# Cross-attention and FP4 FFN in one kernel: where the first FFN tiles, the weight lots and the last outputs stand in the queues

## The diff under test

The x chain of tiles 0 to 3 (FFN steps -4 to -1) is cut into pieces that stand in slots of attention steps 13, 14 and 15. Its squares and transposes use the halves of bank `TB` in place of `SQ` and `XP`. Weight lots 0 to 4 stand in slots 11 to 15 of step 14, lots 5 to 13 in nine slots of step 15. Attention's step 16 (the last values, the last two outputs) is placed inside FFN step 0; on GpSimd the last two additions to `X` follow FFN step 0. `G` and `U` swap banks. Gate and up products of step 0 wait for the last exps. With `EARLY = 0`, lot 0 waits for the last `QP` and for all maxima.

```diff
 def ffn_steps(eng, body):
-    steps(eng, body, 0, 5, (TILES - 10) // 2, 2, TILES + 3, TILES)
+    steps(eng, body, 1, 5, (TILES - 10) // 2, 2, TILES + 3, TILES)
...
-        G = bank(SC[0])[:, 0:FH]
-        U = bank(SC[1])[:, 0:FH]
-        hmax = bank(SC[1])[:, FH:FH + FI // BLK]
+        G = bank(SC[1])[:, 0:FH]
+        U = bank(SC[0])[:, 0:FH]
+        hmax = bank(SC[0])[:, FH:FH + FI // BLK]
...
+        XSQ_FIRST, XP_FIRST = TB.bitcast(int32)[:, 0:D], TB[:, D:2 * D]
...
+        EARLY = 0
+        lot_at = {(B - 2, 11 + n): n for n in range(5)}
+        lot_at.update({(B - 1, s): 5 + n for n, s in enumerate((0, 1, 3, 4, 6, 8, 9, 11, 13))})
...
 GpSimd, attention_step
+                if st.first == B - 3:
+                    ffn_step(Step(-4, TILES, 2))
...
+                if B - 3 <= st.first < B:
+                    ffn_step(Step(st.first - B, TILES, 2))
...
-            steps(pool, attention_step, -LEAD, 2, 2, RING, B - 1, B)
-            for t in (-4, -3):
-                ffn_step(Step(t, TILES, 2))
-            attention_step(Step(B - 1, B, RING))
-            for t in (-2, -1):
-                ffn_step(Step(t, TILES, 2))
+            steps(pool, attention_step, -LEAD, 2, 2, RING, B, B)
             attention_step(Step(B, B, RING))
-            attention_step(Step(B + 1, B, RING))
             pool.wait_ge(sc_ready, B * H + 1)
             for r in range(2):
                 nc.gpsimd.memset(HQ[r][:, FI:], 0.0).then_inc(zeroed, 1)
+            ffn_step(Step(0, TILES, 2))
+            attention_step(Step(B + 1, B, RING))
             ffn_steps(pool, ffn_step)
...
 ScalarE
-                        if st.first == B - 1 and HG * g + j < LOTS:
-                            weights_out(HG * g + j)
+                        x_pieces(st, HG * g + j)
+                        if (st.first, HG * g + j) in lot_at:
+                            weights_out(lot_at[st.first, HG * g + j])
+
+            def x_pieces(st, slot):
+                if st.first == B - 3:
+                    if slot == 5:
+                        x_normal(Step(-3, TILES, 2))
+                if st.first == B - 2:
+                    if slot == 1:
+                        x_normal(Step(-2, TILES, 2))
+                    if slot == 3:
+                        x_square(Step(-2, TILES, 2))
+                if st.first == B - 1:
+                    if slot == 1:
+                        x_normal(Step(-1, TILES, 2))
+                    if slot == 4:
+                        x_high(Step(-1, TILES, 2))
+                    if slot == 7:
+                        x_low(Step(-1, TILES, 2))
+                    if slot == 9:
+                        x_square(Step(-1, TILES, 2))
...
 ScalarE, ffn_step
                 if st.has(0):
                     silu(st, 0)
+                if st.first == 0:
+                    evacuate(Step(B, B, RING), -1, 1)
...
 VectorE
+            def x_pieces(st, slot):
+                if st.first == B - 3:
+                    if slot == 1:
+                        x_front(Step(-4, TILES, 2))
+                    if slot == 8:
+                        x_front(Step(-3, TILES, 2))
+                    if slot == 9:
+                        x_inverse(Step(-3, TILES, 2))
+                if st.first == B - 2:
+                    if slot == 3:
+                        x_front(Step(-2, TILES, 2))
+                    if slot == 4:
+                        x_inverse(Step(-2, TILES, 2))
+                    if slot == 6:
+                        x_round(Step(-2, TILES, 2))
+                if st.first == B - 1:
+                    if slot == 3:
+                        x_front(Step(-1, TILES, 2))
+                        x_inverse(Step(-1, TILES, 2))
+                    if slot == 10:
+                        x_round(Step(-1, TILES, 2))
...
 VectorE, ffn_step
+                if st.first == 0:
+                    denominators(Step(B, B, RING), 0)
+                    output(Step(B, B, RING), 0)
...
+                if st.first == 0:
+                    denominators(Step(B, B, RING), 1)
+                    output(Step(B, B, RING), 1)
...
 TensorE
                 if n == 0:
+                    pe.wait_ge(q_out, 3 * B)
+                if n == EARLY:
                     pe.wait_ge(mx_done, B * H)
...
+            def x_pieces(st, slot):
+                if st.first == B - 1:
+                    if slot == 2:
+                        x_turn(Step(-1, TILES, 2))
+                    if slot == 7:
+                        x_rest(Step(-1, TILES, 2))
...
 TensorE, inner
+                    if a == 0 and st.first == 0:
+                        pe.wait_ge(exp_done, B * H - 2)
                     pe.wait_ge(silu_done, st.times(0, 2, a))
                 elif a == 0:
+                    if st.first == 0:
+                        pe.wait_ge(exp_done, B * H)
...
 TensorE, ffn_step
                 if st.has(0):
                     inner(st, 0, 0)
+                if st.first == 0:
+                    values(Step(B, B, RING), 0)
                 if st.has(1):
...
+                    x_turn(st)
                 if st.has(0):
                     inner(st, 0, 1)
+                    if st.first == 0:
+                        outputs(Step(B, B, RING), 0)
                     inner(st, 1, 0)
...
                 if st.has(0):
                     inner(st, 1, 1)
+                if st.first == 0:
+                    outputs(Step(B, B, RING), 1)
...
-            for t in (-4, -3):
-                ffn_step(Step(t, TILES, 2))
             attention_step(Step(B - 1, B, RING))
             pe.wait_ge(w_out, LOTS)
-            for t in (-2, -1):
-                ffn_step(Step(t, TILES, 2))
-            attention_step(Step(B, B, RING))
+            ffn_step(Step(0, TILES, 2))
             ffn_steps(pe, ffn_step)
```

More of the change, by code:

```diff
@@ L196, in program @@
         HSQ, XSQ = SQ[:, 0:FI], SQ[:, FI:FI + D]
+        XSQ_FIRST, XP_FIRST = TB.bitcast(int32)[:, 0:D], TB[:, D:2 * D]
         HSQ_END = [G.bitcast(int32), SQ[:, 0:FI - FH]]
-        DP_END, HP_END = bank(SC[1])[:, 0:D], [XP.rearrange("p (b c) -> p b c", c=128), TA.rearrange("p (b c) -> p b c", c=128)]
+        DP_END, HP_END = bank(SC[0])[:, 0:D], [XP.rearrange("p (b c) -> p b c", c=128), TA.rearrange("p (b c) -> p b c", c=128)]
         HP = T[:, :, :].rearrange("p a (b c) -> p (a b) c", c=128)[:, 0:NT, :]
@@ L703, in weights_out, with x_normal, x_high, x_low @@
                 nc.scalar.activation(dst, w_bank(n)[:, 0:dst.shape[1]], ACT.Copy).then_inc(wh_out, 1)
+            def x_normal(st):
+                r = st.slot(3, 2)
+                act.wait_ge(fbias_ready, st.times(3, 1, 1))
+                act.wait_ge(xq_ready, st.times(2, 1))
+                gate(act)
+                nc.scalar.activation(XN[r][:, :], tile(st.item(3)), ACT.Identity, bias=fbias[r][:, 0:1],
+                                     scale=frstd[r][:, 0:1]).then_inc(xn_ready, 1)
+            def x_high(st):
+                r = st.slot(1, 2)
+                act.wait_ge(xp_ready, st.times(1, 1, 1))
+                act.wait_ge(gu_ready, st.times(0, 4))
+                src = XP_FIRST if st.first < 0 else XP
+                nc.scalar.activation(XH[r][:, :, :].rearrange("p k t -> p (k t)"), src, ACT.Copy).then_inc(xh_ready, 1)
+            def x_low(st):
+                act.wait_ge(xsub_ready, st.times(1, 1, 1))
+                src = XP_FIRST if st.first < 0 else XP
+                nc.scalar.activation(XL[st.slot(1, 2)][:, :, :].rearrange("p k t -> p (k t)"), src,
+                                     ACT.Copy).then_inc(xt_ready, 1)
+            def x_square(st):
+                r = st.slot(2, 2)
+                act.wait_ge(xm_ready, st.times(2, 1, 1))
+                if st.has(-1):
+                    act.wait_ge(h_grid, st.times(-1, 1, 1))
+                else:
+                    act.wait_ge(x_grid, st.times(1, 1, 1))
+                if st.first == -2:
+                    act.wait_ge(w_out, EARLY)
+                if st.first == 0:
+                    act.wait_ge(w_out, LOTS)
+                dst = XSQ_FIRST if st.first < 0 else XSQ
+                nc.scalar.activation(dst, XN[r][:, :], ACT.Square, scale=CURVE).then_inc(xsq_ready, 1)
             def silu(st, a):
@@ L740, in ffn_step @@
                 if st.has(3):
[L741 to L746, removed]
+                    x_normal(st)
                 if st.has(0):
                     silu(st, 0)
+                if st.first == 0:
+                    evacuate(Step(B, B, RING), -1, 1)
                 if st.first == TILES:
@@ L757, in ffn_step @@
                 if st.has(1):
[L758 to L761, removed]
+                    x_high(st)
                 if st.has(0):
@@ L769, in ffn_step @@
                 if st.has(1):
-                    act.wait_ge(xsub_ready, st.times(1, 1, 1))
-                    nc.scalar.activation(XL[st.slot(1, 2)][:, :, :].rearrange("p k t -> p (k t)"), XP,
```

(101 more changed lines are left out.)

## What the kernel has to compute

```python
def fp4_quant_dequant(x):                  # blocks of 16 along the last dim
    xb = x.reshape(shape[:-1] + (shape[-1] // 16, 16))
    scale = jnp.maximum(jnp.max(jnp.abs(xb), axis=-1, keepdims=True) / 6.0, 1e-12)
    idx = jnp.searchsorted(_MID, jnp.abs(xb / scale))
    return (_GRID[idx] * jnp.sign(xb / scale) * scale).reshape(shape)

def fp4_linear(x, w):
    return jnp.einsum('bsk,nk->bsn', fp4_quant_dequant(x), fp4_quant_dequant(w))

x = x + xattn(layernorm(x), ctx, ctx)      # softmax(q k / 4) v, 16 heads
z = layernorm(x)
h = silu(fp4_linear(z, w_gate)) * fp4_linear(z, w_up)
x = x + fp4_linear(h, w_down)
```

## Baseline

| what | value |
|---|---|
| median of 3 runs (lowest to highest) | 523.78 us (523.04 to 525.84) |
| profiled execution: its time, its span | 523.07 us, 521.2 us |
| PE busy in the span | 481.7 us (92%) |
| DVE busy | 431.6 us (83%) |
| ACT busy | 372.6 us (71%) |
| GpSimd busy | 327.1 us (63%) |
| granted TensorE clock, mean | 0.984 |

### Its profile

The page is one execution under the profiler, slowest core; times in us unless marked ns, Lnnn a source line. Parts: engine busy times, 40 slices in busy tenths (PEclk is TensorE's granted clock), DMA queues, the critical chain, the costliest instruction groups (busy, mean ns, idle before and its releaser), DMA issues.

```text
span 521.2 us, 13665 instructions
## 1 busy us (share of the span) xinstructions
PE 481.7 (92%) x4022; PEld 382.2 (73%) x4036; DVE 431.6 (83%) x1081; ACT 372.6 (71%) x740; POOL 327.1 (63%) x471
## 2 busy tenths in 40 slices
PE   1889899999999999998858899999999999999996
PEld 0245566656666666655528899999999999999996
DVE  3678899999999999986455898889888998889764
ACT  5568899999999999977863556655665657655653
POOL 7846766767777677644444666676667666666442
PEclk9989999999999999999968999999999999999999
DMA  7785777777767777531000000000000000000000
GB/s 212 220 203 141 191 192 204 202 201 193 197 185 193 190 192 203 159 105 43 0 1 1 13 11 21 20 20 10 20 20 20 10 20 20 20 16 15 22 21 31
DMA packets 50321, 48.97 MB, mean 94 GB/s; under 512 B 4848, under 2 KB 48240, under 8 KB 50288
## 3 DMA queue, kind: packets, MB, share of 16 engines
q1 hardware_dynamic: 50288, 48.58, 33.8%
HBM read 18.94 MB, written 4.19 MB: 44 GB/s over the span
## 4 chain that ended last, share of the span: by engine, by line
PE 82%; DVE 6%; issue 4%; ACT 3%; POOL 2%; DMA 2%; POOLq 0%; DVEq 0%; ACTq 0%; SPq 0%
PE SC L1181 22%; PE PV L1181 12%; PE PV L1131 12%; PE MX L1113 11%; PE SC L1099 10%; PE T L1206 4%; DVE MF L806 4%; PE T L1078 2%; PE T L1211 2%; PE T L1046 2%; DMA QS<-MT 2%; PE SC L1206 1%; PE T L1053 1%; PE SC L1211 1%; PE T L1068 1%
## 5 line engine op out<-in xcount | busy, mean ns | idle before, releaser
L806 DVE TENSOR_REDUCE MF<-MX 128x2 f32<-128x512 f32 x256 | 165.0, 683 | 19.3 <-PE MX L1113 15.3
L636 ACT ACTIVATE P<-SC 128x512 f32<-128x512 f32 x256 | 140.4, 607 | 15.9 <-PE SC L1099 15.9
L1113 PE MATMUL MX<-KS,QS 96*128 96x256 bf16 x512 | 103.6, 286 | 5.4 <-DVE MF L806 3.4
L1099 PE MATMUL SC<-QS,KS 98*128 98x256 bf16 x512 | 98.6, 274 | 3.8 <-issue 2.1
L559 POOL TENSOR_TENSOR HQ<-HN,hscale 128x704 f32<-128x704 f32 x31 | 43.2, 1393 | 60.5 <-DVE HN L937 60.5
L739 ACT ACTIVATE HH<-T 128x768 fp32r<-128x768 f32 x31 | 25.2, 813 | 67.2 <-PE T L1206 67.2
L1131 PE MATMUL PV<-P,VA 128*32 128x256 f32 x1024 | 70.3, 393 | 0.9 <-ACT OT L645 0.9
L1099 PEld LDWEIGHTS SC<-QS,KS 98*128 98x128 bf16 x512 | 44.8, 98 | 33.9 <-ACT P L636 14.0
L1181 PE MATMUL SC<-WH,XH 128*128 128x352 f32 x256 | 68.2, 348 | 0.0
L1113 PEld LDWEIGHTS MX<-KS,QS 96*128 96x128 bf16 x512 | 44.9, 99 | 30.7 <-DVE MF L806 22.1
L1181 PE MATMUL SC<-WH,XL 128*128 128x352 f32 x256 | 62.7, 326 | 0.0
(11 more groups left out here) (138 smaller groups left out, 1023.3 us busy)
## 6 DMA issues: line engine op xcount, KB each, us to landing
KS<-KP SPq DMA_DIRECT2D x96, 128.0 KB, 3.8
QS<-QP SPq DMA_DIRECT2D x96, 128.0 KB, 2.4
QN<-in_x_p SPq DMA_DIRECT2D x16, 256.0 KB, 3.2
KT<-in_ctx_t SPq DMA_DIRECT2D x16, 256.0 KB, 5.0
C<-in_ctx SPq DMA_DIRECT2D x16, 256.0 KB, 3.1
X<-in_x SPq DMA_DIRECT2D x16, 256.0 KB, 5.7
out<-OB SPq DMA_DIRECT2D x32, 128.0 KB, 1.7
W<-in_L_ffn_w_up SPq DMA_DIRECT2D x5, 128.0 KB, 6.0
```

The costliest lines, as they stand in the source:

```text
L636: nc.scalar.activation(P[g % 2][:, j, :, :], SC[h % 3][:, :, :], ACT.Exp, scale=0.25).then_inc(exp_done, 1)
L806: nc.vector.tensor_reduce(MF[st.slot(off, 2)][:, :, h:h + 1], MX[h % 2][:, :, :], AX.X, ALU.max, negate=True).then_inc(mx_done, 1)
L1099: last = nc.tensor.matmul(SC[h % 3][:, k, :], KS[r][0:ROWS, h, k * 128:(k + 1) * 128], QS[r][0:ROWS, h, :], start=True, stop=True)
L1113: last = nc.tensor.matmul(MX[h % 2][:, q, :], QS[r][0:PROD, h, q * 128:(q + 1) * 128], KS[r][0:PROD, h, :], start=True, stop=True)
```

## On the chip

Run time went down by 1.6%.

The changed kernel takes 515.19 us (median of 4 runs, 514.63 to 516.84) against 523.41 us for the kernel before beside it (median of 4, 522.32 to 525.84): a ratio of 0.9843, 95% interval 0.9813 to 0.9873. So the gain is 1.6%, and it is clear of the noise. Its profiled execution took 514.63 us, with a span of 512.8 us. PE is busy 482.8 us, DVE 431.8, ACT 372.2 and GpSimd 326.9, each within 1.1 us of before: no work left the kernel, it was only placed differently.

A forecast was written before the change was run, and what follows sets the result against it. The prediction targeted the passage from attention to the FFN, where PE nearly stops: 10.9 + 2.5 + 1 + 1 - 2.3 - 1.4 - 3 is 8.7, less 0.7 for queue waits, 8.0; 523.8 becomes 515.8 us, range 511.5 to 519.5.

The forecast's parts named there:

- a wait that goes: Before attention step 15: ACT's wait of 1.25 us for fbias disappears, worth about 1 us.
- The first product can start near 263.3, about 10.9 us earlier: Passage to the FFN: with tile 0 quantised inside steps 13 to 15, the first FFN product starts about 10.9 us earlier.
- Step 0 at the full clock, an estimated 2.5 us less: FFN step 0: no longer following an idle PE stretch, it should see the full clock, saving an estimated 2.5 us.
- Outputs inside step 0, 2.3 us, and the additions to X, 1.4: FFN step 0: last P V products and output transposes add 2.3 us; GpSimd's additions ahead of the first HN multiply, 1.4.
- Five of fourteen lots leave step 15, four x pieces replace them: about 1 us less: Attention step 15: five weight lots leave, four x pieces on ACT replace them, saving about 1 us.
- DVE's x work in steps 13 and 14 makes the last maxima slip by about 3: Steps 13 and 14: some 5 us of x work on DVE, with 1.6 idle in 12, delays the last maxima about 3.
- The whole gain is spent by x pieces that stall the queues: Steps 13 to 15: x pieces stall all four queues 2 to 3 us at a time; 525 us; same 0.05, slower 0.04.

## Looking back

### Why the prediction was right, and where it missed

**Main cause.** In the kernel before, the first FFN tile was prepared too late. Its layer norm stood ahead of attention's last full step, but its rounding to the FP4 grid (`XQ`), its transposes and their split stood behind that step, on GpSimd also behind work for the next two tiles, and the last P V products and outputs came after them. All this filled the 10.4 us from the last exp to the first FFN product. In the kernel before, PE's first instruction behind attention's last full step waited 3.31 us for `XQ`:

```profile
267.08 0.66 PE L1206 MATMUL SC<-ident,XQ 128*128 128x128 f32 x2 [3.31 <-POOL XQ L570]
```

The change does the whole preparation (the x chain) in the slots of attention's last three steps, and that carries the rest. The first product now starts when the last exp is about to end (264.13 against 264.24 us), and the kernel went from 523.4 to 515.2 us, ratio 0.9843. With the x chain alone put back it took 524.5 us, ratio 1.0012 to before: the other two edits bring nothing without it. With the x chain's edit alone it took 518.8 us, ratio 0.9896. On top of the x chain, moving five of the weight lots takes the ratio from 0.9896 to 0.9861 (outputs in their old place) or from 0.9893 to 0.9843 (outputs interleaved), 1.8 or 2.6 us. Only the second is borne out by the runs: 517.4 to 520.3 us with the lots alone put back, 514.6 to 516.8 in the changed kernel. What the interleaved outputs add isn't settled: with them alone put back the kernel took 516.2 us, ratio 0.9861 (0.9825 to 0.9898), which overlaps with 0.9843 (0.9813 to 0.9873).

**The total.** Predicted 515.8 us, a gain of 8.0; measured 515.19, a gain of 8.2 by the medians, and 8.6 between the two traces at the first transpose of HQ (the quantised hidden tile), with which steady FFN work begins. The sign and the main mechanism were right. That the sum came so close is in part luck: step 15 gained 3.6 us where I had put 1, and steps 13 and 14 cost 4.0 where I had put 3 and taken 1 back for a wait that goes. The two misses, 2.6 and 2.0 us, nearly cancel.

**"The first product can start near 263.3, about 10.9 us earlier": right in the main.** It starts at 264.13, 10.1 us earlier. The time of 263.3 lay even ahead of the end of the last exp in the kernel before, 263.81, and the product waits for the exps; counted from the last exp the wait fell by 10.5 us.

**"Step 0 at the full clock, an estimated 2.5 us less": about right for this order of the queues, not as a rule.** In the kernel before, the clock was 0.50 up to about 278 us, and the first product and the first transpose of HQ were 15.11 us apart. With the x chain early and the outputs put back ahead of step 0, which then holds the same work on PE, but at clock 1.00, they were 12.92 us apart: 2.2 us. All of it lies in step 0's own products, which run without a gap in both, from 274.20 to 281.86 us before and from 266.77 to 272.26 here, 7.66 against 5.49 us. The last of them, first in the kernel before, then in this one:

```profile
281.27 0.59 PE L1181 MATMUL SC<-WH,XL 128*128 128x352 f32 x2
```

```profile
271.68 0.58 PE L1265 MATMUL SC<-WH,XL 128*128 128x352 f32 x2
```

But with the x chain put back, where I kept PE busy with 32 spare transposes, so that the clock in step 0 was 1.00 and not 0.50, the stretch stayed at 19.05 us (19.02 without them) and the kernel at ratio 1.0013. There ACT's first Silu stood behind the layer norm of a later tile (`XN`), which waited for its bias (`fbias`) from GpSimd. So in these two cases the clock was worth something only where PE's own work set the stretch. The page "TensorE: Matmul & The Clock Gate" of the Trainium skill says in its Part 1 that the throttled state is the default and that activity releases it; the traces agree, as 32 transposes whose results nobody reads held the clock up.

**"Outputs inside step 0, 2.3 us, and the additions to X, 1.4": right, as a sum of 3.7.** With the outputs and the additions both put back ahead of step 0 the stretch from the first product to HQ fell from 16.59 to 12.92 us, 3.67 less. The chain of waits of the changed kernel has the additions on it, 1.41 us. But what they cost by themselves is less clear: put behind FFN step 1, they brought the first HQ 0.7 us forward and not 1.4, and the second 0.55 back, and the kernel took 515.95 us, ratio 0.9837, no change.

**"Five of fourteen lots leave step 15, four x pieces replace them: about 1 us less": the term that missed most.** Step 15 fell by 3.6 us, from 16.88 to 13.25. With the lots put back, and nothing else, it took 17.62 us: the five lots are worth 4.4 us there and the x pieces cost 0.7. I priced ACT's busy time alone. A lot is also a turn from PE to ACT to DVE and back to PE, since the two banks are used in turns, and ACT's idle time in step 15 is 2.8 us with all the lots in it and 0.8 with five of them gone, nearly as much again as the 2.2 us of their copies.

**"DVE's x work in steps 13 and 14 makes the last maxima slip by about 3": the size too low, and half of the reason wrong.** The two steps lengthened by 1.8 and 2.2 us, 4.0 in all. Step 13 is the x work: with the x chain put back it took 13.7 us. Step 14 is the lots: with them put back, and the x work still there, it took 14.2 us, as before the change (14.3). The last maxima did slip, by 2.5 us in all (they end at 243.97 and not at 241.45), 0.7 of it in step 14; but there the x work also replaces the wait of 1.25 us for fbias ahead of step 15, which I had counted apart as "about 1".

**"The whole gain is spent by x pieces that stall the queues": didn't happen.** In step 13 such a stall is seen: PE waits 1.15 us for a maximum on DVE behind the second tile's statistics. The step is 1.8 us longer, or 3.4 where the clock halves after the stall.

### What to carry to other kernels

Price a piece moved between in-order queues in both places, from the step that it leaves and the step that it enters, and count the turns that it makes between engines, not its busy time on one. Edits to one hand-over between stages don't add up: here two of three were worth nothing (ratio 1.0012), and five lots ahead of the late x chain made step 14 even longer (17.9 us against 14.3), while the longest serial chain, the x chain, still ended behind the last exp. So take that chain away first. And ask before paying for a full clock whether PE's own work sets the stretch.

### What the runs showed of the hardware

The granted clock can halve after a short stall, and whether it does can differ between two executions with the same instructions up to there. In step 13 PE had one wait of 1.15 us and was busy 0.85 to 1.00 of 2 us around it. In three traces (with the weight lots put back, with the last additions to X behind FFN step 1, and with the x chain's edit alone) the clock then went to 0.50 for about 3 us, and the step took 17.0 to 17.1 us; in two others with the same stall (the changed kernel, and the one with the outputs put back) it stayed at 1.00, and the step took 15.5. The kernel with the later additions is the changed kernel up to FFN step 1, so its edit can't be the reason, and what is stays open. Where the clock falls later matters as well. In the changed kernel it is 0.50 from 274 to 276, in FFN step 1, where PE waits for the h chain anyway, and the second HQ comes 7.41 us after the first. Where it falls around the first HQ and so in step 2, with the x chain, the outputs or the lots put back, the second HQ comes 8.7 to 10.0 us after the first.

The changed kernel's table load of ScalarE, where it turns from exp to Silu, between XN and the first Silu:

```profile
264.02 0.70 ACT L736 ACTIVATE XN<-X,fbias,frstd 128x256 f32<-128x256 f32 x1
264.73 1.28 ACT L769 ACT_TABLE_LOAD   x1
266.03 0.47 ACT L769 ACTIVATE SG<-SC 128x352 f32<-128x352 f32 x1
```

From the end of XN (264.72) to the start of Silu 1.31 us pass. The page "ScalarE: Activation LUTs" of the Trainium skill, in "What ACT_TABLE_LOAD costs", gives about 1283 ns for the load and a drain of about 1380 ns with it, 2.66 us for a switch of sets; here the load agrees and no drain is seen, so the measured 1.31 us is what the switch cost.
